# Scan in place: the state-space stage keeps its states where the decays were

**Profile.** The page is one execution under the profiler, slowest core; times in us unless marked ns, Lnnn a source line. Parts: engine busy times, 40 slices in busy tenths (PEclk is TensorE's granted clock), DMA queues, the critical chain, the costliest instruction groups (busy, mean ns, idle before and its releaser), DMA issues. The chain is left out here.

```text
span 2795.7 us, 42597 instructions
## 1 busy us (share of the span) xinstructions
PE 2443.5 (87%) x11664; PEld 1826.7 (65%) x11682; DVE 1919.0 (69%) x3101; ACT 1361.7 (49%) x2693; POOL 1603.2 (57%) x1162
## 2 busy tenths in 40 slices
PE   6898987669793899999989927999999999999799
PEld 2333432267572888888889926778778777877544
DVE  6999999867463447755555556766776776566497
ACT  4566665343562444433333314555555555555377
POOL 2656565532555788877677556655664665444122
PEclk8999999989896899999999968999999999999999
DMA  6889898745676998998887464544444543343101
GB/s 200 289 268 304 271 301 278 227 149 197 237 270 229 321 327 293 318 315 309 284 298 263 153 188 133 188 132 128 158 138 138 159 157 109 104 131 106 61 24 38
DMA packets 273571, 572.68 MB, mean 205 GB/s; under 512 B 26752, under 2 KB 92416, under 8 KB 272656
## 3 DMA queue, kind: packets, MB, share of 16 engines
q1 hardware_dynamic: 188912, 373.67, 41.1%
q10 hardware_dynamic: 64032, 130.18, 13.2%
q0 software_dynamic: 20480, 67.13, 7.0%
HBM read 362.22 MB, written 208.67 MB: 204 GB/s over the span
## 5 line engine op out<-in xcount | busy, mean ns | idle before, releaser
L626 POOL TENSOR_TENSOR b_u<-du,bc 128x1024 f32<-128x1024 f32 x128 | 301.2, 2353 | 209.4 <-DVE c_state L700 113.2
L452 PE MATMUL ps_y<-c_state,ident 128*128 128x512 f32 x512 | 255.3, 625 | 87.2 <-DVE c_state L700 87.1
L2041 ACT ACTIVATE prob<-ps_s,neg,q_rs 128x512 f32<-128x512 f32 x256 | 197.1, 774 | 266.5 <-DVE neg L2231 262.9
L691 DVE TENSOR_TENSOR_SCAN state<-ps_decay,b_u 128x1024 f32<-128x1024 f32 x128 | 292.7, 2287 | 14.6 <-POOL b_u L626 2.3
L2135 POOL TENSOR_SCALAR prob<-prob,rden 128x512 f32<-128x512 f32 x256 | 175.7, 696 | 200.8 <-DVE rden L2239 200.8
L452 PEld LDWEIGHTS ps_y<-c_state,ident 128*128 128x128 f32 x512 | 93.1, 194 | 232.3 <-DVE c_state L700 139.5
L1457 PE MATMUL ps_gu<-w_gu_high,rows_t_high 128*128 (+1 forms) x636 | 231.6, 364 | 6.2 <-POOLq L1402 4.0
L524 ACT ACTIVATE ps_decay<-delta,a_neg 128x511 f32<-128x511 f32 x256 | 165.6, 681 | 140.1 <-DVE state L691 139.2
L1395 POOL TENSOR_TENSOR w_gu_low<-raw_gu,w_gu_high 128x1536 fp32r<-128x1536 f32 x63 | 220.0, 3493 | 0.0
L100 POOL DMA_INDIRECT rows_dram<-xn,pos_row x128 | 129.2, 1010 | 154.4 <-DMA rows_dram<-xn,pos_row 67.4
L1457 PE MATMUL ps_gu<-w_gu_low,rows_t_high 128*128 (+1 forms) x636 | 216.5, 340 | 0.0
(11 more groups left out here) (354 smaller groups left out, 6492.8 us busy)
## 6 DMA issues: line engine op xcount, KB each, us to landing
bc<-bc_dram SPq DMA_DIRECT2D x128, 512.0 KB
raw_gu<-in_gate_up SPq DMA_DIRECT2D x64, 768.0 KB, 5.8
rows<-rows_dram ACTq DMA_DIRECT2D x162, 256.0 KB, 4.8
y_dram<-y ACTq DMA_DIRECT2D x158, 256.0 KB, 4.2
rows_dram<-zeros SPq DMA_DIRECT2D x46, 768.0 KB
w_q<-wq_dram SPq DMA_DIRECT2D x64, 512.0 KB, 3.7
w_o<-wo_dram SPq DMA_DIRECT2D x16, 2048.0 KB, 8.6
raw_dn<-in_down SPq DMA_DIRECT2D x64, 384.0 KB, 6.9
```

Of the source, the lines that this page charges most:

```text
L452: mm = pe.matmul(ps_y[e][:, :], c.ident[:, :], c_state[:, q % 2, g, :], start=False, stop=False)
L626: pool.tensor_tensor(out=b_u[:, q % 2, :, :], in0=slot(du, n).rearrange("p (a l) -> p a l", a=1).broadcast_to([P, G, SEQ]), in1=bc[:, g % ...
L691: dve.tensor_tensor_scan(state[:, q % 2, :], decay[q % 2][:, :], b_u[:, q % 2, :, :].rearrange("p g l -> p (g l)"), 0.0, ALU.mult, ALU.add ...
L2041: act.activation(prob[:, qt, :], ps_s[qt % 2][:, :], ACT.Exp, scale=q_rs[:, k % 2, qt:qt + 1], bias=neg[:, qt:qt + 1], accum_out=den[:, qt ...
```

**Starting point.**

| what | value |
|---|---|
| time, median of 3 runs | 2801.73 us (2801.39 to 2806.69) |
| the profiled execution | 2797.93 us, its span 2795.7 us |
| VectorE busy, whole span | 1919.0 us (69%) |
| state-space steps, 50 to 556 us: VectorE busy | 484.33 of 506 us |
| the same stretch: TensorE, ScalarE, GpSimd busy | 417.71, 289.20, 300.20 us |
| mean TensorE clock granted, 180 to 305 us | 0.98 of full |

**Computes.**

```python
def step(state, xs):
    d_t, B_t, C_t, u_t = xs
    dA = jnp.exp(d_t[..., None] * A)                                # A: 512 channels x 16 states
    state = state * dA + (d_t * u_t)[..., None] * B_t[:, None, :]
    y_t = jnp.einsum('ben,bn->be', state, C_t)
    return (state, y_t)
...
_, ys = jax.lax.scan(step, state0, xs)                              # 512 positions, batch 4
y = y + D[None, :, None] * u
y = y * jax.nn.silu(z)
```

**Patch.** The `state` tile is gone. The scan writes its result over the decays in PSUM and the product reads it from there. Since the scan now overwrites column 512, ScalarE clears that column in every step ahead of the two Exp (column 0 is left at zero times the old value plus the input by the scan, and the scan starts from 0.0 there). The decays of step q now wait for the product of step q - 2 where they waited for its scan. On VectorE the order scan(q+1), product(q) becomes scan(q), product(q), and the scan's wait for a product falls away.

```diff
-        state, c_state = p.sb("state", [P, 2, G * SEQ]), p.sb("c_state", [P, 2, G, SEQ])
+        c_state = p.sb("c_state", [P, 2, G, SEQ])
@@ decays(q), ScalarE
-                wait(act, scanned, q - 1)
+                wait(act, product_made, q - 1)
+                for g in range(1, G):
+                    act.activation(decay[q % 2][:, g * SEQ:g * SEQ + 1], zero2[:, 0:1], ACT.Copy)
@@ scan(q), VectorE
-                wait(dve, product_made, q - 1)
-                dve.tensor_tensor_scan(state[:, q % 2, :], decay[q % 2][:, :],
+                dve.tensor_tensor_scan(decay[q % 2][:, :], decay[q % 2][:, :],
                                        b_u[:, q % 2, :, :].rearrange("p g l -> p (g l)"),
                                        0.0, ALU.mult, ALU.add).then_inc(scanned, 1)
@@ product(q), VectorE
-                                  in0=state[:, q % 2, :].rearrange("p (g l) -> p g l", g=G),
+                                  in0=decay[q % 2][:, :].rearrange("p (g l) -> p g l", g=G),
@@ the loop of VectorE
-            scan(0)
             for q in range(BATCH * STEPS):
-                if q + 1 < BATCH * STEPS:
-                    scan(q + 1)
+                scan(q)
                 product(q)
                 also(q // STEPS, q % STEPS)
```

**Estimate beforehand.** The prediction took VectorE to bound the state-space steps, 3.6 us a step. Its terms summed as 2802 - 15 - 5 + 30 + 8 = 2820 us, with 2815 us likeliest and a range of 2793 to 2835.

**Outcome.** The kernel now needs 1.0% more time.

The changed kernel takes 2829.48 us (median of 4 runs, 2824.93 to 2835.26) against 2801.56 us of the kernel before (4 runs): 1.0102 times as long, 95% interval 1.0074 to 1.013. It is slower by 28 us. The profiled execution has a span of 2826.4 us, 30.7 us over before.

A forecast was written before the change was run, and what follows sets the result against it.

The forecast's parts named there:

- VectorE's waits at the turns: At three batch turns, VectorE's make_du waits for ScalarE's delta copies: 11.6 us a turn, 30 us net of earlier idle.
- ScalarE may hide part of the turns: At the batch turns, ScalarE may hide part of the waits, so 2815 us is likeliest instead of the sum 2820.
- VectorE's operations with all operands in SBUF meet GpSimd's b_u behind a product: In the steps, den, both and rest behind a product meet b_u: about 1 us each time, some 8 us lost.
- Decays hidden "in steady steps": ScalarE's decays start a product later, but about 1.5 us of work hides in a 3.6 us step; no cost counted.
- The product freed of b_u: VectorE's product, reading PSUM, no longer slowed by GpSimd's b_u: (1388 - 1270) ns x 128 = 15 us gained.
- The chain that changes places: On VectorE, scan-product gap and overlap swap places with the new order: 0 to 10 us gained, say 5.
- The reason given for the gain: In VectorE's steps, the product is free of b_u once it reads PSUM, like the scan: 15 us.
- The rival named: At the turns, ScalarE's copies come early enough, only the freed product counts: 2787 us; chance of faster by over 0.2%: 0.15.

**Why the forecast was right, and where its sizes were off.**

The forecast was slower, 2815 us likeliest, 2793 to 2835 us; the kernel took 2829.48 us, against 2801.56 us before. The main cause of the measured outcome is the one it named. At each of the three turns from one batch to the next, VectorE's `make_du` needs four copies into `delta` from ScalarE; these stand behind ScalarE's decays, and the decays now wait for VectorE's own last product, so VectorE stands still. In all, make_du waited 5.2 us before and 37.4 us after. With make_du moved one step later and nothing else, it waited 3.0 us, and the kernel took 2800.55 us, where the kernel before took 2799.14 us. With ScalarE's copies moved ahead of the decays instead, it waited 17.1 us and the kernel took 2806.52 us.

Term by term, on the state-space steps, whose last product started 32.6 us later (the terms of the forecast add up to 18):

- *VectorE's waits at the turns, +30 us.* Measured +32.2. For the four waits of a turn it forecast 4.5, 3.3, 2.2 and 1.6 us; those of the second turn were 4.52, 3.47, 3.06 and 1.49. The third was under-sized: there the copy waits for TensorE's sum as well.
- *ScalarE may hide part of the turns*, for which the sum of 2820 was taken down to 2815 us. It hid nothing; this step failed.
- *VectorE's operations with all operands in SBUF meet GpSimd's b_u behind a product, +8 us.* The mechanism was right, the size was off: +9.0 us for `den` and +3.9 us for the three small operations of the first batch, 12.9 us. With b_u made to wait for the product, `den` went from 980 back to 420 ns and the last product started 13.6 us sooner.
- *Decays hidden "in steady steps", nothing in the sum.* Nearly: where ScalarE also loads tables and makes `u`, three scans wait for its decays, 3.1 us, and two products wait for TensorE, 2.1 us. (The first scan waits 2.3 us in both kernels.) Together +5.2 us.
- *The product freed of b_u, -15 us.* Measured -20.7: 128 times 1388 to 1225 ns. The forecast took 1.27 us for a product that runs alone, but a b_u still lay 0.19 us in that one; products that met none took 1.19 to 1.22 us, so there was more to gain.
- *The chain that changes places, -5 us, 0 to -10.* This step failed: it cost some 2 us. Before, VectorE idled 12.3 us in the short gaps of 93 scans that stood right behind a product, and its operations overlapped by 16.3 us in all; after, it idles 11.4 us in the gaps between scan and product, and the overlaps are 13.1 us. An even step gains 0.04 us by that. But in the 33 steps with another operation between product and scan there was no such gap before; now the product stands right behind its scan in every step, with a gap of 0.09 us.

That is 32.2 + 12.9 + 5.2 - 20.7 + 2 = 31.6 of the 32.6 us. That the time fell within the range is in part luck: the losses were 12 us larger than forecast, the gain about the same, and the range was wide enough.

*The reason given for the gain* was that a product that reads PSUM is free of b_u. The trace bears that out, but it isn't what earned most of the time. With the new order and the state still in SBUF the product's mean was 1255 ns, which is 17 of the 20.7 us. It starts 0.19 us ahead of b_u there, and b_u is then the one that is held, 3.27 instead of 2.35 us, which costs time only where `den` or the like stands behind. PSUM decides where b_u is first: there a product took 3.09 us from SBUF and 1.23 us from PSUM, and where the overlap was only 0.24 and 0.23 us, 1.32 and 1.22 us.

The rival named, that ScalarE's copies come early enough and only the freed product counts (2787 us), is excluded by the 37.4 us of waits and by the measured time.

The runs also say which part of the change opened the waits, which the forecast left to the decays' wait for the product alone. With VectorE's order changed and the state left in SBUF the kernel took 2830.36 us and `du` waited 26.4 us; with the scan in place and the old order `du` waited 36.8 us and the scans waited 184.7 us for their decays, 2992.4 us in all (one run). Either part is enough: the order takes a scan and a product out from between ScalarE's release and `make_du`, the in-place scan moves the release itself behind the product, and both together give 37.4 us. What was not tried is make_du a step later together with b_u behind the product. With make_du a step later, `den` and the three small operations still took some 9 us more than before (11.1 for 6.1 us, and three times 3.9 for 2.6 us), which the second edit might give back; this is an estimate, and not what the whole kernel would make of it.

**What to carry to other kernels.**

When an engine's order is changed or a buffer's release moves to a later consumer, look past the even steps to the places where a second engine's side work hangs behind that release and the first engine waits for it: the three turns took 38 us longer here, 32 us of it in such waits, where the stretches between them had gained 11. Before running two engines side by side, ask which one starts first: the one that starts second pays, and it should be the one nobody waits for. And when such a loss is found, moving the waiting operation one step later is a cheap test, and here it was the cure as well: four moved calls brought the last product of the steps forward by 36.0 us, and the kernel back to the time before the change, though no lower.

**What the runs showed of the hardware.**

A VectorE and a GpSimd instruction that both read two operands from SBUF did not share: whichever started first ran at its own speed, the other was longer by about what it had to wait. Three cases are in the traces. With b_u first, a product from SBUF took 2.21 us over an overlap of 1.13 us in the kernel before, and 3.09 us over one of 2.01 us with the new order alone, where products that met no b_u took 1.19 to 1.23 us. With the product first, b_u took 3.27 us instead of 2.35. With the product from PSUM, both were undisturbed over an overlap of 1.0 us (1.23 and 2.36 us), and so was a product that lay wholly inside b_u (1.23 us). `den`, with a single tensor input in SBUF, was held too: 1.57 to 1.77 us where b_u was running, 0.41 to 0.43 us where not. The Trainium skill, page "SBUF — State Buffer", section "Who interferes with whom", says that a VectorE instruction with two SBUF inputs contends with a GpSimd one that reads SBUF and that issue order, not the shape, decides who blocks. The traces agree, and the run with the order alone shows the second half of it (b_u of 3.27 us), which the trace of the kernel before could not.

The in-place scan over a PSUM tile costs what the scan from PSUM to SBUF did (2288 and 2287 ns), and the product read its state from either place in the same time (median 1225 ns from PSUM, 1226 ns from SBUF with the order alone). A product that depends on the scan just ahead of it on VectorE started 0.08 to 0.09 us after that one's end, a scan that did not depend on the product ahead 0.08 to 0.09 us before its end (one scan ended at 288.18, its product ran from 288.26 to 289.49, and the next scan started at 289.40). In the kernel before, where the scan waited for the product ahead, it started 0.14 us after its end. ScalarE's clearing of a single column took 0.15 to 0.17 us.
